# A static schedule for eight cores: cross-attention fills placed less far ahead of the preceding step's scores

**Profile.** The page is one execution under the profiler, slowest core; times in us unless marked ns, Lnnn a source line. Parts: engine busy times, 40 slices in busy tenths (PEclk is TensorE's granted clock), DMA queues, the critical chain, the costliest instruction groups (busy, mean ns, idle before and its releaser), DMA issues.

```text
span 1031.7 us, 27065 instructions; the slowest of 8 cores (1017.3 to 1031.7 us)
## 1 busy us (share of the span) xinstructions
PE 821.5 (80%) x11064; PEld 480.7 (47%) x11064; DVE 762.7 (74%) x1217; ACT 660.0 (64%) x1260; POOL 156.0 (15%) x408
## 2 busy tenths in 40 slices
PE   5549884745767767787776889997999999999997
PEld 4427663523333334333342333464555666566664
DVE  6735032489998989999898996757577688788870
ACT  4132222412777768886663689875777798788896
POOL 3120421123332324100001000001000000000000
PEclk9569776855899989999888899998999899999999
DMA  8678114243324343321103021313132224223200
GB/s 209 112 165 216 50 37 108 70 86 74 78 64 112 83 95 83 74 52 27 37 1 93 2 71 44 80 38 93 39 95 65 67 62 107 53 58 81 51 4 7
DMA packets 73984, 75.91 MB, mean 74 GB/s; under 512 B 10233, under 2 KB 66103, under 8 KB 71736
## 3 DMA queue, kind: packets, MB, share of 16 engines
q1 hardware_dynamic: 73862, 74.19, 30.4%
HBM read 50.20 MB, written 23.86 MB: 72 GB/s over the span
## 4 chain that ended last, share of the span: by engine, by line
PE 44%; DVE 19%; ACT 9%; issue 8%; DMA 5%; SPq 2%; POOL 1%; DVEq 0%; ACTq 0%; POOLq 0%
PE net_psum L1096 12%; PE net_psum L1049 11%; PE net_psum L1069 9%; ACT net_probs L1270 6%; DVE net_space L1379 6%; DVE net_top_a L1375 5%; DVE net_top_b L1395 4%; PE net_psum L1077 2%; DVE net_stat_s L1389 1%; ACT net_space L1257 1%; DMA net_side_space<-ctx_turned 1%; PE net_psum L1171 1%; DMA net_side_space<-ctx_normed 1%; PE net_psum L1191 1%; SPq L333 1%
## 5 line engine op out<-in xcount | busy, mean ns | idle before, releaser
L1270 ACT ACTIVATE net_probs<-net_psum,net_exp_bias_plain 128x512 f32<-128x512 f32 (+1 forms) x464 | 284.5, 690 | 64.2 <-PE net_psum L1069 62.1
L1389 DVE TENSOR_REDUCE net_partial<-net_psum 128x1 f32<-128x512 f32 (+1 forms) x416 | 252.3, 663 | 51.9 <-PE net_psum L1049 51.2
L1049 PE MATMUL net_psum<-ks_cross,qs_cross 128*32 128x512 bf16 (+3 forms) x2304 | 222.9, 340 | 50.1 <-DVE net_space L1379 41.9
L1069 PE MATMUL net_psum<-qs_cross,ks_cross 128*32 128x256 bf16 (+1 forms) x3680 | 229.1, 274 | 20.6 <-ACT net_probs L1270 13.7
L1096 PE MATMUL net_psum<-net_probs,net_values_x 128*32 128x256 f32 (+1 forms) x2496 | 172.8, 391 | 14.1 <-ACT net_probs L1270 11.7
L1069 PEld LDWEIGHTS net_psum<-qs_cross,ks_cross 128*32 128x32 bf16 (+1 forms) x3680 | 127.5, 98 | 100.0 <-ACT net_probs L1270 37.6
L1270 ACT ACTIVATE net_probs<-net_psum,net_exp_bias_topk 128x512 f32<-128x512 f32 (+1 forms) x208 | 134.8, 687 | 37.3 <-PE net_psum L1077 36.4
L1257 ACT ACTIVATE net_space<-net_psum 128x512 bf16<-128x512 f32 (+1 forms) x208 | 116.7, 598 | 28.5 <-PE net_psum L1069 28.2
L1049 PEld LDWEIGHTS net_psum<-ks_cross,qs_cross 128*32 128x32 bf16 (+1 forms) x2304 | 76.1, 97 | 117.1 <-DVE net_space L1379 45.2
L1375 DVE MAX8 net_top_a<-net_psum 128x8 f32<-128x1601 f32 x64 | 116.6, 1822 | 17.4 <-PE net_psum L1049 17.2
L1395 DVE MAX8 net_top_b<-net_space 128x8 f32<-128x1601 f32 x64 | 116.9, 1826 | 1.7
(11 more groups left out here) (260 smaller groups left out, 898.5 us busy)
## 6 DMA issues: line engine op xcount, KB each, us to landing
ks_cross<-k_cross SPq DMA_DIRECT2D x72, 300.2 KB
k_cross<-net_side_space SPq DMA_DIRECT2D x30, 192.0 KB
net_values_x<-v_cross SPq DMA_DIRECT2D x12, 432.0 KB, 3.5
v_cross<-net_side_rows SPq DMA_DIRECT2D x30, 144.0 KB
qs_cross<-q_parts SPq DMA_DIRECT2D x24, 150.0 KB, 6.9
q_parts<-w_mod_sb SPq DMA_DIRECT2D x15, 192.0 KB, 2.2
q_parts<-w_first_sb SPq DMA_DIRECT2D x15, 192.0 KB, 2.5
ks_self<-k_self SPq DMA_DIRECT2D x48, 48.0 KB
```

The source lines that it names most:

```text
L1049: last = pe.matmul(out[s0:s1, at:at + c1 - c0], qs[l][g][0:ROWS_ALL, h, qt * 128 + s0:qt * 128 + s1], ks[l][g][0:ROWS_ALL, h, c0:c1], star ...
L1069: last = pe.matmul(bank("st", l, n, u)[s0:s1, i * width:(i + 1) * width], ks[l][g][0:ROWS_ALL, h, c * 128 + s0:c * 128 + s1], qs[l][g][0:R ...
L1270: act.activation(probs[0:p, slot["probs", l, n, c][0], q0:q0 + BANK], bank("st", l, n, u)[0:p, :], ACT.Exp, bias=exp_bias["topk" if kind = ...
L1389: dve.tensor_reduce(out, psum[:, first_bank, 0:k * width].rearrange("p (k n) -> p k n", k=k), AX.X, ALU.max, negate=True).then_inc(s_free[ ...
```

**Timings so far.**

- median time of 3 runs: 1029.89 us
- profiled execution, its own time: 1033.54 us
- span of the profiled core (core 0, the slowest): 1031.7 us
- spans of the cores: 1017.3 to 1031.7 us
- TensorE matmuls busy: 821.5 us (80%)
- VectorE busy: 762.7 us (74%)
- ScalarE busy: 660.0 us (64%)
- GpSimd busy: 156.0 us (15%)
- chain that ended last, by engine: PE 44%, DVE 19%, ACT 9%, issue 8%, DMA 5%

**Reference program.**

```python
# block 1: top-k cross-attention            (instances "topk")
scores = einsum('bqhd,bkhd->bhqk', q, k) / sqrt(D)     # 256 x 1601 per head
top_s, top_i = top_k(scores, 16)
attn = softmax(top_s)
o = einsum('bhqk,bhqkd->bqhd', attn, gather(v, top_i)) @ w_co + b_co
# blocks 2 and 3: plain cross-attention     (instances "cross")
attn = softmax(einsum('bhnd,bhsd->bhns', q, k) * D ** -0.5)
o = einsum('bhns,bhsd->bhnd', attn, v) @ W + b
# between them, per batch element: x += gate * o; layer norm; MLP; layer norm; self-attention;
# so the queries of a batch element's next cross-attention need its previous one to be finished
```

**Modification.** A fill of a plain step used to have the rank of the preceding step's scores less 0.45 of a step; now it is less 0.3. For a fill of a top-k step the 0.45 becomes 0.2. The numbers enter only the ranks, so what changes is the fixed order of instructions on the engines and, through it, the PSUM banks and probability buffers given out; the instructions themselves and their sizes stay.

```diff
@@ -347,6 +347,7 @@
 P_RING = 6
 LATER = QUADS + 0.5
 V_FIRST = 6
+LEAD_TOPK, LEAD_CROSS = 0.2, 0.3
 VW = H * (D + 1)
@@ -464,7 +465,6 @@
         if l == "s":
             base = LATER if b == 0 and layer > 0 else -1000 + 10 * (0 if layer == 0 else 3) + b + 5
         one = "early" if l == "s" and a == 0 else "one"
-        lead = 0.45 if l == "x" else 0.0
         if a > 0:
             last = (("pv", l, 4 * a - 1, len(lane.pairs()) - 1), 0.2)
@@ -489,7 +489,7 @@
             for i in range(nf):
-                rank = base + g - 1 - lead + i / nf if l == "x" else base
+                rank = base + g - 1 - (LEAD_TOPK if kind == "topk" else LEAD_CROSS) + i / nf if l == "x" else base
                 after = loaded if i == 0 else [(("fill", l, n, i - 1), 0)]
```

**Forecast.** The prediction took VectorE to bound the top-k stage and sought gains only in idle time: 1.9 us from the serial part and 0.5 us from the tail, 2.4 us less in all, giving 1027.5 us, range 1020 to 1036 us.

**Outcome.** The edit cost 1.0% of the run time.

| | before | after |
|---|---|---|
| median time | 1029.49 us (1028.85 to 1031.27, 4 runs) | 1041.76 us (1039.86 to 1044.10, 4 runs) |
| profiled execution, its own time | 1033.54 us | 1039.86 us |
| spans of the cores | 1017.3 to 1031.7 us | 1024.7 to 1038.1 us |
| TensorE, VectorE, ScalarE busy | 821.5, 762.7, 660.0 us | 812.8, 764.4, 659.2 us |

The change makes the kernel slower: the ratio is 1.0104, with a 95% interval of 1.0078 to 1.0130. The engines do the same work (VectorE's busy time differs by 1.7 us, ScalarE's by 0.8, and TensorE's is 8.7 us less), so the time went into waits. In a second set of runs of both kernels the ratio was 1.0089 (1.0064 to 1.0114). Some executions fall into a slower state in which one die runs at a lower clock; every ratio and interval here is estimated from the others alone, and so can differ from the ratio of two medians by up to 0.002.

What follows compares the result with a forecast made beforehand.

Steps and rivals of the forecast that it cites:

- the top-k lead does nothing: Top-k stage: VectorE is the bound and a fill still outranks the scores at a lead of 0.2, so nothing expected.
- later plain fills let the top-k scores end sooner: Where top-k scores overlap the first plain fills: serial part starts at most 2.6 us earlier, 1.9 us of it counted.
- more fill work would be left for the serial gap: Serial MLP, projection and self-attention of the second batch element: later plain fills leave more fill work for its 8.14 us gap.
- The tail: Stretch without fills, TensorE busy 24.04 of 32 us: shortens by 0.15 of a step, giving perhaps 0.5 us.
- The way to the other side: Plain steps: slack 8 us, not 12; TensorE stands 0.6 us in twelve steps, 1037 us; slower by over 0.2%: chance 0.30.

**Why the prediction was wrong.**

The main cause of the measured 1.04% is the DMA queue. The new ranks put three context loads and one transfer of shift rows directly behind refills of key tiles, three DMAs of 300 KB each, and TensorE, which can't leave its fixed order, stood 3.5, 6.0, 5.7 and about 5.4 us for them (means of the cores). With these four transfers moved ahead of the refills, and nothing else altered, the kernel went from 1042.0 us to 1026.1 us: from 0.9% slower than before the change to 0.6% faster. Moving the context loads alone brought the ratio from 1.0104 to 1.0013, moving the shift rows alone from 1.0089 to 1.0040. The prediction gave no term to the queue.

The Trainium skill, in "DMA: Bandwidth & Descriptors", section "Queues, rings and completion order", says that on each DMA engine the descriptors of one issuer's queue "are consumed in ring order". The traces agree as far as they go: 6 KB issued 1.25 us after the start of a 900 KB refill were waited for until 6.6 us after their own issue, and moved ahead of the refill they cost TensorE no wait there. No run here tells an order within the queue from bytes that share the same engines.

Steps 0 to 7 are top-k, steps 8 to 23 plain. A step's fills yield its row shifts, which go by a DMA of 6 KB (the shift rows) before TensorE can compute the step's scores a second time; "the shift of step 4" is the moment when VectorE begins its last operation on them.

- **That the top-k lead does nothing.** The prediction held that VectorE is the bound of the top-k stage and that a fill still outranks the scores at a lead of 0.2, so nothing would change there. This is the step that failed. The order of TensorE differs from the fourth fill of step 1 on, and with it the order of the queue, which the prediction never looked at. From the shift of step 0 to that of step 4 the cores took 200.6 us in place of 189.9, and between 345 and 450 us VectorE was busy 86.6 of 105 us on core 7, the slowest of the changed kernel, where it had been busy 99.4. VectorE is the bound, but TensorE feeds it in a fixed order, and in three places a fill stood behind a projection of context rows that waited for its load. With those three loads issued ahead of the refills the same stretch took 190.0 us.
- **That later plain fills let the top-k scores end sooner (1.9 us).** No run shows this gain. With only the lead of the plain steps altered, to 0.3, the kernel took 1034.5 us (ratio 1.0033); the last top-k step's output came 5.6 us earlier than before, but the shift of that step had already come 5.4 us earlier, where the order is still that of the kernel before, so this is a difference between two executions and 0.2 us are left. What did bring the serial part forward was the lead of the top-k steps, to which the prediction gave no value: alone it shortened the stretch from step 4's shift to the end of the second element's self-attention from 284.8 to 278.7 us.
- **That more fill work would be left for the serial gap.** The prediction read VectorE's 26.5 us of waiting for fills between 600 and 800 us as room to gain. The wait grew instead, from 26.9 to 34.5 us (means of the cores), and it does not measure the loss: in the kernel with both kinds of transfer moved, the fastest of all, it is 36.6 us. Its longest piece on the slowest core of the changed kernel, 4.6 us, ends at 760.2 us, before TensorE stands for the late shift rows.
- **The tail (0.5 us).** The prediction took a shorter stretch behind the last fills for a gain. From the last shift known to the end the changed kernel took 29.0 us against 31.1 before. This is no gain: the outputs of step 21 came 5.9 us late and the end 6.5 us, so the stretch is shorter because its start moved back.
- **The way to the other side (1037 us).** As the strongest case for a slower kernel the prediction had TensorE stand for shift rows in each of twelve steps, because fills end less far ahead of the scores. It named the right transfer and the wrong reason. From the output of step 12 to the end the changed kernel took 216.0 us against 217.5, so the steady steps lost nothing. The cost was one stand of about 5.4 us, from the place on the queue, and it went away, with the lead still 0.3, when the rows were issued first. Two of its figures were off as well. A plain step took 20.8 us, not 26 (mean from step 12 to step 23, before the change). And the 6.75 us read as what the DMA needs for itself came with a refill ahead of it: in the kernel before, core 0, the shift rows were issued 1.6 us after the start of a refill, while one such transfer of 6 KB in a self-attention, issued 10 us after the start of the last refill, took 1.93 us:

```profile
498.88 1.11 SPq L333 DMA_DIRECT2D ks_cross<-k_cross  x3
500.48 0.73 SPq L890 DMA_DIRECT2D qs_cross<-net_shift_rows_x  x1
```

```profile
194.87 1.93 DMA qs_self<-net_shift_rows_s
```

The loss does not simply add up. The lead of the top-k steps alone cost 0.40%, that of the plain steps alone 0.33%, both together 1.04%; what the stretch between the two places gives back depends on the order there, and that part was not taken apart.

The granted clock of TensorE fell with the stands. On core 7 of the changed kernel TensorE worked 0.60 us between 365 and 370 us, and in the 5 us behind that the granted clock was 0.50, the lower level (1.2 GHz):

```profile
365.00:370.00 5.00, 0.60 (x8) 0.12 (x8) 3.77 (x4) 1.24 (x3) 0.08 (x1) 0.88 0.87 176
370.00:375.00 5.00, 3.29 (x11) 2.50 (x12) 0.43 (x2) 1.18 (x4) 0.00 (x0) 0.50 0.40 94
```

The projection behind the 6.11 us stand took 1.22 us for two matmuls there, against 0.70 us for two of the same size in the kernel before at 365.65 us. How much of the loss that adds was not measured by itself.

**What to carry to other kernels.**

When a rank, a lead or a priority in a fixed schedule is altered, compare the order of the DMA queue too, and ask of each transfer that an in-order engine will wait for: what bulk now stands ahead of it? A small urgent transfer goes ahead of a refill that nobody needs for two or three steps. A schedule made from fixed landing times (2.2 us for a context load here, where 7.4 us were seen behind a refill) can't see this: by its own assumed lengths this one ends 4 us earlier with the new leads (881 against 885 us), and on the chip it took 12 us longer. So an order may look bad until one or two kinds of transfer are moved: here it was 0.9% slower than the old one as it stood and 0.6% faster with them moved, though the old order with transfers moved was not run.

**What the runs showed of the hardware.**

A context load of 128 KB landed after a median of 3.7 us between 340 and 460 us on one core before the change, and 7.4 us after its issue when it followed a key refill; 6 KB of shift rows took 6.6 us behind one. For shift rows of the cross-attentions on core 7, before the change, after it and with both kinds of transfer moved, TensorE waited where they followed the start of a refill by 1.3 to 2.7 us (four times, 3.0 to 5.6 us), and nowhere where they followed it by 4.9 us or more. A smaller load was no quicker: one of 32.5 KB, issued 3.6 us after the start of a refill, took 7.5 us in the kernel before (core 7, 368.06 us). The same kernel's spans differ by 13 us between the cores of one execution (1024.7 to 1038.1 us), more than the whole effect, so the differences between fixed points, averaged over the cores, were what made the places readable: in A, the stretch from the shift of step 0 to that of step 4, kernels that share an order differ by 0.4 us (200.6, 200.4 and 200.2 us) to 2.4 us (189.9 and 187.5 us), and the effect there is 10.7 us.
